# A fused attention and mixture-of-experts block: reordered front and end, transposed router logits, and another order of up and down products

**Trace summary.** One profiled execution on the slowest core, in us unless ns is written; L12 is line 12 of the kernel. 1 busy time (PEld: TensorE's weight loads), 2 busy tenths in 40 slices (PEclk: granted clock), 3 DMA queues, 4 the chain that ended last, 5 costly groups with the idle time before them and its releaser, 6 DMA issues.

```text
span 90.0 us, 1076 instructions; the slowest of 8 cores (86.9 to 90.1 us)
## 1 busy us (share of the span) xinstructions
PE 80.7 (90%) x329; PEld 55.8 (62%) x329; DVE 55.9 (62%) x140; ACT 44.0 (49%) x65; POOL 28.8 (32%) x47
## 2 busy tenths in 40 slices
PE   6999996896999999999999999999999777777980
PEld 2268863572998627878878856656786444444850
DVE  5624418525435999331953307689699999999570
ACT  2324505628505360599999889585999300000000
POOL 6046141992120000007970580972022222220000
PEclk9999555569555555999999999999999999999999
DMA  1989999999999200000000050629646666661003
GB/s 37 296 176 224 270 323 291 294 328 320 339 364 308 103 0 0 0 0 0 0 0 4 16 217 7 227 86 379 240 177 229 237 233 229 231 233 66 0 0 117
DMA packets 5189, 14.86 MB, mean 165 GB/s; under 512 B 832, under 2 KB 1344, under 8 KB 5184
## 3 DMA queue, kind: packets, MB, share of 16 engines
q0 software_dynamic: 2592, 9.31, 29.6%
q1 hardware_dynamic: 2304, 5.28, 20.5%
q10 hardware_dynamic: 288, 0.22, 0.8%
HBM read 8.24 MB, written 0.26 MB: 94 GB/s over the span
## 4 chain that ended last, share of the span: by engine, by line
PE 68%; DVE 18%; issue 7%; ACT 4%; DVEq 0%; ACTq 0%
PE banks L876 10%; PE banks L870 10%; PE banks L871 10%; DVE g_lo L653 9%; PE banks L902 6%; PE banks L762 5%; DVE own L646 4%; PE banks L857 2%; PE banks L823 2%; PE banks L847 2%; PE banks L893 2%; PE banks L914 2%; PE banks L922 2%; PE banks L837 1%; DVE up_raw L646 1%
## 5 line engine op out<-in xcount | busy, mean ns | idle before, releaser
L646 DVE TENSOR_TENSOR own<-own,banks 128x1024 f32<-128x1024 f32 x11 | 13.3, 1217 | 9.0 <-ACT own L508 9.0
L504 ACT ACTIVATE own<-banks 128x1024 f32<-128x1024 f32 x13 | 13.0, 1027 | 8.1 <-PE banks L876 8.0
L870 PE MATMUL banks<-x_hi,up_hi 128*128 128x512 f32 x34 | 16.4, 483 | 0.6 <-ACT x_hi L488 0.6
L876 PE MATMUL banks<-x_lo,up_hi 128*128 128x512 f32 x34 | 14.8, 440 | 0.0
L871 PE MATMUL banks<-x_hi,up_lo 128*128 128x512 f32 x34 | 14.6, 429 | 0.0
L508 ACT ACTIVATE own<-own 128x1024 f32<-128x1024 f32 x13 | 13.4, 1054 | 0.0
L340 POOL TENSOR_TENSOR up_lo<-up_raw,up_hi 128x512 fp32r<-128x512 f32 (+1 forms) x5 | 6.8, 1404 | 15.7 <-DVE own L644 15.7
L914 PE MATMUL banks<-g_lo,dn_hi 128*128 128x512 f32 x24 | 8.2, 424 | 3.7 <-DVE g_lo L653 3.6
L653 DVE TENSOR_TENSOR g_lo<-own,g_hi 128x1024 fp32r<-128x1024 f32 x8 | 9.9, 1250 | 0.0
L870 PEld LDWEIGHTS banks<-x_hi,up_hi 128*128 128x128 f32 x34 | 7.1, 210 | 4.5 <-issue 1.5
L910 PE MATMUL banks<-g_hi,dn_hi 128*128 128x512 f32 x24 | 9.8, 409 | 0.0
(11 more groups left out here) (166 smaller groups left out, 114.4 us busy)
## 6 DMA issues: line engine op xcount, KB each, us to landing
g_hi<-own POOLq DMA_DIRECT2D x8, 512.0 KB, 3.0
dn_raw<-in_dn SPq DMA_DIRECT2D x4, 512.0 KB, 16.9
g_hi<-up_raw POOLq DMA_DIRECT2D x4, 512.0 KB, 2.9
dn_hi<-in_dn POOLq DMA_DIRECT2D x3, 512.0 KB, 13.9
up_raw<-in_up SPq DMA_DIRECT2D x3, 256.0 KB, 4.6
up_raw<-in_up SPq DMA_DIRECT2D x2, 384.0 KB, 7.1
up_hi<-in_up POOLq DMA_DIRECT2D x2, 384.0 KB, 12.4
up_raw<-in_up SPq DMA_DIRECT2D x1, 640.0 KB, 9.8
```

What stands on the lines that cost most here:

```text
L504: act.activation(act_t[j], h_ps[SLOT_OF[j]], ACT.Relu).then_inc(s_relu, 1)
L646: dve.tensor_tensor(act_t[j], act_t[j], weight.unsqueeze(1).to_broadcast([P, PAIR, NTOK]), ALU.mult).then_inc(s_g, PAIR)
L870: pe.matmul(h, up_hi[:, i, :], x_hi[:], start=True, stop=False)
L876: ins = pe.matmul(h, up_hi[:, i, :], x_lo[:], start=False, stop=True)
```

**Timings so far.**

| what | us |
|---|---|
| median of 3 runs | 93.01 (93.0 to 95.04) |
| the profiled execution | 92.26 |
| its span on the slowest core, core 4 | 90.06 |
| spans of the eight cores | 87.0, 89.2, 89.0, 88.3, 90.1, 90.0, 86.9, 88.0 |
| busy on core 4: TensorE, VectorE, ScalarE, GpSimd | 80.7, 55.9, 44.0, 28.8 |

**Computes.**

```python
ln = lambda x: (x - mean(x)) / sqrt(var(x) + 1e-5)
# cross attention, one head of 8 features, repeated 16 times before Wout
q, k, v = ln(x) @ Wq + bq, ctx @ Wk + bk, ctx @ Wv + bv
s = q @ k.T / sqrt(128)
s = (s - mean(s)) / (std(s, ddof=1) + 1e-8) + where(mask, -1e-32, 0)
x = x + tanh(g_xattn) * (tile(softmax(s) @ v, 16) @ Wout + bout)
# mixture of experts on xf = ln(x): 64 experts of 64 features, and a shared one of 256
scores = sigmoid(xf @ router_w.T); sfc = scores + correction_bias
# the 4 best of 8 groups by the sum of their two best sfc, then the 8 best experts in these
tw = scores[chosen] / (sum(scores[chosen]) + 1e-20) * 2.5
routed = sum_e combine[:, e] * (relu(xf @ up_w[e]) ** 2 @ down_w[e])
shared = relu(xf @ shared_up_w) ** 2 @ shared_down_w
return x + tanh(g_ffn) * (routed + shared)
```

**Patch.**

- `AHEAD` goes from 14 to 13, `UP_AFTER` goes, and up 13 + j stands ahead of down j.
- The front: `x2h` is begun right behind `su`, and four filler matmuls follow it; then come `mout` and `bias` (now in the bank of `o_ps`), and v behind `z_s`. `x2h`'s second half moves to another bank, which no longer waits for `z_s`. ScalarE rounds the first three chunks of the up weights in one go; VectorE takes over the copy of `mout`, and copies `v_s`, `mout`, `bias_c` and makes `rw_lo` behind `p_n` and not ahead of `z_s`. `p_e` and `den` go to SBUF. GpSimd waits for `p_n` before its low parts.
- The logits: three matmuls of 512 columns with the router's weights as the stationary side give them transposed; ScalarE copies them, and four transposes put the tokens on partitions. Both high products of pair 0 stand ahead of the sums of squares.
- The end: pair 15's low part goes to the last pair's two banks, behind that pair's own products. VectorE makes the sum over `o_ps` in two parts.

```diff
@@ -106,15 +106,14 @@
-AHEAD = 14
-UP_AFTER = {1: 14, 2: 15, 3: 16}
+AHEAD = 13
 ROUTED_WEIGHTS = 6
...
 G_LEAD = 2
-WARM = [8, 2, 0]
+WARM = [8, 2, 4]
 UP_LO_POOL = (1, 2, 3)
@@ -191,6 +190,8 @@
         rden = sb("rden", [P, NT])
+        p_e = sb("p_e", [P, NT, SEQ])
+        den = sb("den", [P, NT])
         pT = sb("pT", [P, 2, P])
@@ -260,20 +261,20 @@
         wv_ps = bkB[:, 0:D]
-        v_ps = bkB[:, 2 * D:6 * D].rearrange("p (i b d) -> p i b d", i=2, b=2)
-        moutT_ps = o_ps[:, 0:D]
-        bias_ps = o_ps[:, 2 * D:2 * D + 1]
-        mout_ps = x2c_ps[:, 0:2 * H]
+        moutT_ps = o_ps[:, 4 * P - D:4 * P]
+        mout_ps = o_ps[:, 0:2 * H]
+        bias_ps = o_ps[:, 2 * H:2 * H + 1]
+        v_ps = banks[:, 3, 0:4 * D].rearrange("p (i b d) -> p i b d", i=2, b=2)
         a_ps = [banks[:, k, 0:NTOK // 2] for k in (1, 2)]
...
         qgq = banks[:, 2, 320:320 + NT]
-        p_e = [bank[:, 256:256 + 2 * SEQ].rearrange("p (t k) -> p t k", k=SEQ) for bank in (bkA, o_ps)]
-        den = [bank[:, 192:192 + 2] for bank in (bkA, o_ps)]
         su_ps = banks[:, 0:NT, 0:SEQ + D]
         pT_ps = [bkA[:, 0:P], banks[:, 0, 0:P]]
-        x2h_ps = [x2c_ps[:, 0:NTOK // 2], banks[:, 3, 0:NTOK // 2]]
+        x2h_ps = [x2c_ps[:, 0:NTOK // 2], bkB[:, 0:NTOK // 2]]
         ss_ps = bkA[:, 0:NT]
+        lgT_ps = o_ps[0:NE]
+        lgT = ctxT[0:NE]
         lg_ps = bkB[:, 0:NT * NE].rearrange("p (t e) -> p t e", e=NE)
@@ -407,6 +408,7 @@
                 pool.dma_start(dn_hi[:, split(units), :], dn[:, units, :]).then_inc(l_dnhi[c], 16)
+            pool.wait_ge(s_pn, 2)
             for p in UP_LO_POOL:
@@ -464,19 +466,13 @@
             act.activation(moutT[:], moutT_ps, ACT.Copy, scale=tg[:, 0:1]).then_inc(s_mt, 1)
-            up_high(0)
-            act.wait_ge(s_mp, 1)
-            act.copy(mout[0:D], mout_ps[0:D]).then_inc(s_m, 1)
+            for c in range(UP_BY_ACT):
+                up_high(c)
             act.copy(rw_hi[:], par("rwT")).then_inc(s_rwhi, 1)
-            up_high(1)
...
                 act.wait_ge(s_z, t + 1)
-                if t == 2:
-                    act.wait_ge(s_bias, 1)
-                act.activation(p_e[t // 2][:, t % 2, :], z_s[:, t, :], ACT.Exp,
-                               accum_out=den[t // 2][:, t % 2:t % 2 + 1]).then_inc(s_p, 1)
-            up_high(2)
+                act.activation(p_e[:, t, :], z_s[:, t, :], ACT.Exp, accum_out=den[:, t:t + 1]).then_inc(s_p, 1)
             act.wait_ge(s_pTp, 1)
@@ -507,9 +503,11 @@
+            act.wait_ge(s_lgTp, 1)
+            act.copy(lgT, lgT_ps).then_inc(s_lgT, 1)
+            relu(0)
             act.wait_ge(s_logit, 1)
             act.activation(score[:], logit[:], ACT.Sigmoid).then_inc(s_score, 1)
-            relu(0)
             done = 0
@@ -521,8 +519,8 @@
             for k in range(NPAIR):
-                if k in UP_AFTER:
-                    relu(UP_AFTER[k])
+                if AHEAD + k < NPAIR:
+                    relu(AHEAD + k)
                 while done < min(NPAIR, k + SQ_LEAD + 1):
@@ -582,15 +580,7 @@
-            dve.wait_ge(s_vp, 1)
-            for t in range(2):
-                rows = slice(t * SEQ, (t + 1) * SEQ)
-                dve.tensor_copy(v_s[rows, t], v_ps[rows]).then_inc(s_v, 1)
-            dve.wait_ge(s_biasp, 1)
-            dve.tensor_copy(bias_c[:], bias_ps).then_inc(s_bias, 1)
             up_low(dve, 0)
-            dve.wait_ge(s_rwhi, 1)
-            dve.tensor_tensor(rw_lo[:], par("rwT"), rw_hi[:].bitcast(F32), ALU.subtract).then_inc(s_rwlo, 1)
             dve.wait_ge(s_sigma, 1)
@@ -604,12 +594,21 @@
                 dve.wait_ge(s_p, 2 * (i + 1))
-                dve.reciprocal(rden[:, two], den[i]).then_inc(s_rden, 1)
+                dve.reciprocal(rden[:, two], den[:, two]).then_inc(s_rden, 1)
                 dve.wait_ge(s_rden, i + 1)
-                dve.tensor_tensor(p_n[:, two, :], p_e[i], rden[:, two].unsqueeze(2).to_broadcast([P, 2, SEQ]),
+                dve.tensor_tensor(p_n[:, two, :], p_e[:, two, :], rden[:, two].unsqueeze(2).to_broadcast([P, 2, SEQ]),
                                   ALU.mult).then_inc(s_pn, 1)
+            dve.wait_ge(s_vp, 1)
+            for t in range(2):
+                rows = slice(t * SEQ, (t + 1) * SEQ)
+                dve.tensor_copy(v_s[rows, t], v_ps[rows]).then_inc(s_v, 1)
             dve.wait_ge(s_pTp, 2)
             dve.tensor_copy(pT[:, 1, :], pT_ps[1]).then_inc(s_pT1, 1)
+            dve.wait_ge(s_mp, 2)
+            dve.tensor_copy(mout[0:D], mout_ps[0:D]).then_inc(s_m, 1)
+            dve.tensor_copy(bias_c[:], bias_ps).then_inc(s_bias, 1)
+            dve.wait_ge(s_rwhi, 1)
+            dve.tensor_tensor(rw_lo[:], par("rwT"), rw_hi[:].bitcast(F32), ALU.subtract).then_inc(s_rwlo, 1)
             dve.wait_ge(s_ap, 2)
@@ -742,11 +741,10 @@
             dve.wait_ge(s_down, NPAIR - 1)
-            dve.scalar_tensor_tensor(out=y, in0=o_ps, scalar=ob[:], in1=xT[:], op0=ALU.add,
-                                     op1=ALU.add).then_inc(s_sum, 1)
-            dve.wait_ge(s_sum, 1)
             for k, cols in enumerate(LAST):
-
+                dve.scalar_tensor_tensor(out=y[:, cols], in0=o_ps[:, cols], scalar=ob[:], in1=xT[:, cols], op0=ALU.add,
+                                         op1=ALU.add).then_inc(s_sum, 1)
+                dve.wait_ge(s_sum, k + 1)
                 dve.wait_ge(s_last, k + 1)
@@ -816,30 +814,27 @@
+            pe.wait_ge(s_mt, 1)
             pe.wait_ge(s_wv, 1)
+            for i in range(2):
+                pe.matmul(x2h_ps[i], cmat[:, 0:H], xT[:, HALF[i]], start=True, stop=False)
+            keep_warm(o_ps, WARM[2])
+            pe.matmul(mout_ps[0:D], moutT[:], cmat[:], start=True, stop=True)
+            pe.wait_ge(s_ob, 1)
+            pe.matmul(bias_ps, cmat[:, 0:H], ob[:], start=True, stop=True).then_inc(s_mp, 2)
+
             pe.wait_ge(s_ctxv, 1)
+            pe.wait_ge(s_z, NT)
             for i in range(2):
...
             ins.then_inc(s_vp, 1)
-            pe.wait_ge(s_mt, 1)
-            pe.matmul(mout_ps[0:D], moutT[:], cmat[:], start=True, stop=True).then_inc(s_mp, 1)
-            pe.wait_ge(s_ob, 1)
-            pe.matmul(bias_ps, cmat[:, 0:H], ob[:], start=True, stop=True).then_inc(s_biasp, 1)
-            pe.wait_ge(s_v, 2)
-
-
-            for i in range(2):
-                if i == 0:
-                    pe.wait_ge(s_m, 1)
-                else:
-                    pe.wait_ge(s_z, NT)
-                pe.matmul(x2h_ps[i], cmat[:, 0:H], xT[:, HALF[i]], start=True, stop=False)
...
+            pe.wait_ge(s_v, 2)
             for i in range(2):
@@ -848,12 +843,14 @@
+            pe.wait_ge(s_m, 1)
             for i in range(2):
...
+                pe.wait_ge(s_lgT, 1)
                 pe.matmul(o_ps, mout[0:D, H:2 * H], a_s[0:D, :], start=True, stop=False)
@@ -882,18 +879,14 @@
+            def full_last():
+
+                for part, cols in enumerate(LAST):
+                    for k, i in enumerate(range(NU - PAIR, NU)):
+                        pe.matmul(last_ps[part], dn_raw[:, i, :], act_t[NPAIR - 1][:, k, cols], start=(k == 0), stop=False)
+
             def down_product(j):
                 units = range(j * PAIR, (j + 1) * PAIR)
-                if j == NPAIR - 1:
-
-                    pe.wait_ge(l_dnfull, 16 * len(DN_FULL))
-                    pe.wait_ge(s_g, PAIR * (j + 1))
-                    for part, cols in enumerate(LAST):
-                        for k, i in enumerate(units):
-                            ins = pe.matmul(last_ps[part], dn_raw[:, i, :], act_t[j][:, k, cols], start=(k == 0),
-                                            stop=(k == PAIR - 1))
-                        ins.then_inc(s_last, 1)
-                    return
                 if j in FULL:
@@ -908,12 +901,22 @@
                     pe.matmul(o_ps, dn_hi[:, i - SPLIT.start, :], hi, start=False, stop=False)
-                    pe.matmul(o_ps, dn_lo[:, i - SPLIT.start, :], hi, start=False, stop=False)
+                    ins = pe.matmul(o_ps, dn_lo[:, i - SPLIT.start, :], hi, start=False, stop=(i == SPLIT.stop - 1))
+                if j < NPAIR - 2:
+                    pe.wait_ge(s_lo, j - FULL_FIRST + 1)
+                    for k, i in enumerate(units):
+                        ins = pe.matmul(o_ps, dn_hi[:, i - SPLIT.start, :], g_lo[j % NG_T][:, k, :], start=False, stop=False)
+                    ins.then_inc(s_down, 1)
+                    return
+                ins.then_inc(s_down, 1)
+                pe.wait_ge(s_g, PAIR * NPAIR)
+                full_last()
                 pe.wait_ge(s_lo, j - FULL_FIRST + 1)
-                for k, i in enumerate(units):
-                    ins = pe.matmul(o_ps, dn_hi[:, i - SPLIT.start, :], g_lo[j % NG_T][:, k, :], start=False,
-                                    stop=(i == SPLIT.stop - 1))
-                ins.then_inc(s_down, 1)
+                for part, cols in enumerate(LAST):
+                    for k, i in enumerate(units):
```

(42 more changed lines are left out.)

**Estimate beforehand.** Bound by the slowest core, whose end follows its first down product, delayed by a late clock. 90.06 - 2.65 (earlier first down product) + 0.7 (end) = 88.1, with 2.2 around it 90.3 us; range 88.9 to 92.3.

**After the run.** New time over old: 0.970, so faster.

The changed kernel takes **90.33 us** (median of 4 runs, 89.95 to 92.25), the kernel before 94.03 in the same series (4 runs, 93.0 to 96.94); the ratio is **0.970, 95% interval 0.966 to 0.974**. The profiled execution took 90.25 us. Forecast were 90.3 and, for the slowest core's span, 88.1. In most executions of the later runs one die, mostly that of cores 0 to 3, fell behind (its cores show 0.81 in the profiles for 4 to 15 us, from a point between 41 and 51 us on), so their table gives, beside the median of all runs, the executions in which the dies kept level (within 1% of one another and 1.5% of the kernel's fastest, which does not rule out a stretch of 0.81) and the slowest of cores 4 to 7.

A forecast was written before the change was run, and what follows sets the result against it.

The forecast's parts named there:

- What bounds it: Slowest core, core 4: whatever moves the first down product moves the end; 2.65 us earlier there, VectorE's stretch behind it unchanged.
- The order of ups and downs, zero: Thirteen ups, then up and down in turn: same order as before on TensorE and ScalarE, no wait added, zero.
- The front, +0.3: Front on a low-clock core: fillers use up what the earlier z gives, first transpose of p at 17.45, 0.3 us later.
- From there to the clock: Behind the first up: 128-row matmuls from 26.2 run 5.5 us, beyond the longest delay, 4.3, so the clock returns at 29.95.
- The transposes: Four logit transposes, 0.75 us, taken as harmless to the clock (sum 90.3), though a skill rule says they don't count as matmuls.
- From the clock to the first down product: High-clock matmuls at 0.233, attention_out 1.25, then 10.23 us from 39.6: first down product at 49.8 instead of 52.47.
- The routing, slack 0.2: Routing ready at 39.4, TensorE needs it at 39.6; slack falls from 5.2 to 0.2 us; nothing counted.
- The end, +0.7: Behind the last matmuls VectorE's sum in two parts costs 0.7 us more, bounds 0.35 and 0.9; the matmul reorder gains nothing.
- The first: Rival: every core gets its clock in the front too, near 15, first up some 1.4 us earlier: 88.9 us; chance 0.18.
- The second: Rival: logit transposes cut the first run, clock waits for the run behind attention_out: 91.8 to 93.3 us; chance 0.18.
- The fourth: Rival, slower: the slowest core also misses the run behind attention_out, clock later than 36.2: 93.0 to 95 us; chance 0.05.
- The third: Rival: the routing is late for the routed weights' transposes by 0.5 to 1 us: 90.8 to 91.3 us; chance 0.07.

The follow-up runs named there:

- the logits alone: The kernel before with only the transposed logits and their new place; front and end as before: 92.57 us median, before 94.99.
- series 2: Second of three follow-up series, each on one chip with before run in it: before 95.54 us, changed kernel 91.66.
- the front alone: The kernel before with only the new front, fillers included; logits and end as before; run twice: 97.29 and 95.96 us, before 94.99 and 94.94.
- all three: The changed kernel with the end of before, no filler matmuls and attention_out behind pair 4: 90.20 us, ratio to before 0.981.
- the old end: The changed kernel with the end of before (TensorE's last order and one sum over 512 columns): 91.80 us, before 94.99.
- series 3: Third of three follow-up series, each on one chip with before run in it: before 94.94 us, changed kernel 91.14, ratio 0.986.

**Why the prediction came out right, and where it did not.**

**What bounds it.** Held: the first down product moved by 2.71 us (forecast 2.65), the stretch behind it kept its length, and the end moved by as much, less its own price.

**The order of ups and downs, zero.** The stretch from the routed weights to the first down product shows no wait; it was not tried alone.

**The front, +0.3.** From su to the first transpose of p: 7.02 us before (10.13 to 17.15), 7.31 now (10.42 to 17.73): +0.29. The fillers fill what the earlier z gave, as the kernel without them shows: 5.92 (10.02 to 15.94). p was ready at 15.55, not 14.9, still 2 us ahead of its turn. VectorE's copies lay beside the products of pT x v. The first up came at 23.06, not 22.65: su itself started 0.29 late, by 0.1 the rest.

**From there to the clock.** 30.07 where 29.95 was forecast, the run's start at 26.49 where 26.2 was. But the step's argument, that a run of 5.5 us gets the clock because it is beyond the longest delay, 4.3, **failed**: delays of 2.8 to 6.0 us were measured in kernels with these logits, core 2 had 5.8 us of run and no clock, and core 4's 3.6 was a short one. Three delays of one trace were taken for a range; its upper end was 1.7 us too low. It cost nothing here because the cores whose clock stays low in the front had 3.6 to 4.1 us, seven of them over five profiles of kernels with this front and these logits, and the long delays came on cores whose front had been fast. Nothing in the prediction says why that should be so, and it is not so in general: such cores had 3.6 to 5.5 us without the fillers and 2.9 to 5.7 with the logits alone. That the clock came at 30 and not behind attention_out on core 4 was thus in part luck, and what sets the length of the delay stays open.

**The transposes.** On core 4 the clock rose amid the four transposes of the logits (29.65 to 30.27), and the longest delays came with transposes in the run (6.0) and without any (5.7). So here they don't hold it back by anything that these runs resolve. The Trainium skill, "TensorE: Matmul & The Clock Gate", Part 4 (PE-mode transpose), says that they don't count as a matmul does; by that rule the long delays should be tied to them, and they are not. What did cut a run was attention_out's 8-row matmul: moved alone, in the kernel before, it gave 1.3 us or more.

**From the clock to the first down product.** 49.76 against 49.8 is two misses that cancel. The first up was 0.41 late, the clock 0.12, and the routed weights' transposes came 0.17 late (39.77 for 39.6). Against it up matmuls took 0.227 us instead of 0.233, so that from these transposes to the first down product it was 9.99 us instead of 10.23, 0.24 less. That gain was in no term.

**The routing, slack 0.2.** Sized too small: 0.5 for the first transpose, from 8.87 us between logit and first transpose in the kernel that waits for it (30.18 to 39.05) against 9.40 here (30.37 to 39.77).

**The end, +0.7.** 0.74 to 0.79 us.

**Rivals.** The first (all cores get their clock in the front) came true on six of eight cores and did not set the time: core 4 got none and set it, with core 1 level by its late store. The second (the clock only behind attention_out) came true on core 2, and on one core in series 2. The fourth, two missed runs, was met on no core of the changed kernel; two cores of the front alone came near it, with the clock 5.6 and 5.7 us behind attention_out. The third did not occur.

**What to carry to other kernels.**

Where the time is that of the slowest of eight cores and the clock is a draw on each, cost a step on the core that draws badly: fillers that sped up four cores in five cost 1.4 us at the first up product, and 0.9 at the first down product, on the rest, which mostly set the time. Keep matmuls with few rows out of the first dense run behind a slow stretch; moving one line there was worth a third to two thirds of this whole change. And take the delay of a clock from all the cores of several profiles: three of one trace gave 3.1 to 4.3 where 2.6 to 6.0 were met later.

**What the runs showed of the hardware that was not expected.**

Nine of the fourteen profiles have one or two cores that reach `su` some 2.3 us late, core 1 of the changed kernel above among them. TensorE's opening on core 4 of "all three", then on core 3:

```profile
5.92 1.12 PE L774 MATMUL banks<-ident,x_s 128*128 128x128 f32 x4
6.83 1.72 PE L779 MATMUL banks<-pa_s,ctxT 128*128 128x8 f32 x8
8.40 1.85 PE L785 MATMUL banks<-wq_c,xT 128*128 128x8 f32 x8
...
12.48 0.55 PE L813 MATMUL banks<-kg,qT 32*64 32x72 f32 x16
```

```profile
5.80 0.81 PE L774 MATMUL banks<-ident,x_s 128*128 128x128 f32 x4
6.45 0.96 PE L779 MATMUL banks<-pa_s,ctxT 128*128 128x8 f32 x8
7.26 1.04 PE L785 MATMUL banks<-wq_c,xT 128*128 128x8 f32 x8
...
10.04 0.55 PE L813 MATMUL banks<-kg,qT 32*64 32x72 f32 x16
```

The same matmuls take 1.4 to 1.8 times as long, and a low clock ahead of `su` would explain it. No record shows it: on these cores the record of the clock begins only at 16 us or later and counts as 1.00 ahead of that. Such cores were the slowest in the profiles of the logits alone, the old end, "all three" and the changed kernel of series 3. What decides it was not tried. The second thing is the matmul of 512 columns, 0.233 us before and 0.227 to 0.232 in the kernels with the new front, at the same granted 1.00, without a cause that I can name.
